# The first four-round removal of a top-k sort, taken back from ScalarE and GpSimd by VectorE

## The chip, the cores and the metric

The kernel runs on one core of a Trainium2 chip. The time is the device time of one execution in microseconds (us); lower is better. The chip has five engines that work at the same time and wait for each other through semaphores: TensorE (PE in the profile, PEld for its weight loads), VectorE (DVE), ScalarE (ACT), GpSimd (POOL), and SyncE (SP), which starts the transfers.

## The reference

The reference is one block of a vision model on 64 images of 3 x 224 x 224: patches are embedded into tokens of 192 features, one linear attention step is added, and then a mixture of 16 experts and a shared one runs on every token. What matters here is the gate of the experts. For each of the 16 experts:

```python
gate_feature = hidden_states * pe[i] @ gate_w + gate_b
gate_weight, gate_idx = jax.lax.top_k(gate_feature, K)      # the 96 largest of 192, in order
gate_weight = jax.nn.softmax(gate_weight, axis=-1)
gathered = jnp.take_along_axis(hidden_states, gate_idx, axis=-1)
y = y + _moe_mlp(gathered * gate_weight, eg_w[i], eu_w[i], ed_w[i])
```

Then come a normalisation, a two-layer perceptron and the residual.

## The kernel before, in words

The 64 x 197 tokens are cut into 99 tiles of 128 tokens. A loop body (`body(k, parity)` on every engine) does three things for three tiles at once: it sorts tile k, it gathers and weighs tile k - 1 and runs its first experts, and it finishes tile k - 2. The bodies for k below 62 also embed one more image each and run its attention; those from 62 on have no image work. I call them **image tiles** and **later tiles**. Bodies 3 to 60 and 63 to 98 lie in two hardware loops with two bodies to a turn, so that every second body (odd k) begins behind the jump of a loop. Bodies 99 and 100 sort nothing.

**The sort (VectorE).** The 16 experts' features `g` are sorted as 8 pairs. A pair takes 12 rounds. Each round finds the eight largest values (line 1587, MAX8), their places (line 1592, FIND_INDEX8) and then removes them from `g`, so that the next round finds the next eight (line 1606, MATCH_REPLACE8), each for both experts of the pair. The last round of a pair removes nothing, which leaves 8 x 11 = 88 removals a tile. `ORDER` writes out the 96 steps of a tile: four rounds of pair 0, four of pair 1, of 2, of 3, then rounds 4 to 7 of the same pairs, then rounds 8 to 11, then the same for pairs 4 to 7. Such a piece of four rounds is a run.

**The removals of the other engines.** 16 of the 88 removals, those that end the first and the second run of each pair (`KILLS`), are not done by VectorE. ScalarE compares the features with the eighth value that was found (`compare`, lines 1208 and 1210), GpSimd adds each feature's place (`add_places`, line 1434), ScalarE turns that into the amount to subtract (`decide`, line 1217), and GpSimd subtracts it from `g` (`apply`, line 1442). Meanwhile VectorE sorts other pairs: it comes back to the pair 12 steps later, and waits there (line 1587) if the subtraction is not done. 

**The stream of the other engines.** They go through 48 rounds a tile, and the table `KILL_ROUNDS` says in which round ScalarE does the comparison of which removal; the addition and the decision follow one round later and the subtraction two rounds later. In each round TensorE broadcasts the indices of one group of 8 tokens (`pair`, lines 955 and 956), ScalarE makes a one-hot mask of them (`marks`, line 1234), TensorE multiplies it with the token's features (`p_cand`, line 968), ScalarE copies that (`cand`, line 1240), GpSimd multiplies (`keep`, line 1467) and TensorE accumulates (line 981). There is one buffer for `pair`, so that TensorE's next broadcast waits for ScalarE's mask. Between these stand the exponentials of the softmax in rounds 0 to 3 (line 1341), the experts' blocks (lines 1017, 1331, 1332, 1462 and 1029), the image's work, the gates of the next tile (lines 943 and 1189), and the conversion of the found indices: ScalarE casts them (lines 1226 and 1228), SyncE sends them on (`terms`, lines 874 and 875), and ScalarE reads the next part of the indices (line 1200) once that transfer has landed.

**Where the streams meet.** VectorE starts a tile with the negated maxima (`nmax`, line 1561), for which ScalarE waits before its first round (line 1200). VectorE waits in step 11 for the sums of ScalarE's exponentials (line 1568), and at the removals of the others. The order of work on each engine is fixed by the code.

Of the kernel before, what the change touches and what calls it, by code (L numbers as in the profile page):

```python
# [36 lines left out]
ROUNDS = K // 8  # L37
# [89 lines left out]
RUN = 4  # L127
ADD_LAG, DECIDE_LAG, APPLY_LAG = 1, 2, 2
ORDER = [(pairs[s // ROUNDS], s % ROUNDS + j) for s in range(0, 2 * ROUNDS, RUN) for pairs in STREAMS for j in range(RUN)]
KILLS = [(pair, r) for pair, r in ORDER if r % RUN == RUN - 1 and r < ROUNDS - 1]  # L130
KILL_ROUNDS = [2, 5, 7, 9, 11, 13, 15, 17, 27, 29, 31, 33, 35, 37, 39, 41]


def after_run(pairs, place):
# [10 lines left out]
FLOAT_ROUND, SPLIT_ROUND, CAST_ROUND = 25, 26, 35  # L145
SORT_INCS = 2 * 2 * ROUNDS * (E // 2) - 2 * len(KILLS)
SPLIT = 3


def wait(engine, semaphore, value):  # L150

    if isinstance(value, int) and value <= 0:
        return
    engine.wait_ge(semaphore, value)
# [378 lines left out]
def phase_b(nc, t, h1_dram, x2_dram, parts_dram, out, held):  # L533

    with ExitStack() as ctx:
# [258 lines left out]
        def sorts(k):  # L794
            return not isinstance(k, int) or k < TILES
# [35 lines left out]
        with nc.Block() as block:  # L831
# [345 lines left out]
            def _(act):  # L1177
# [24 lines left out]
                def compare(k, parity, n):  # L1202

                    pair, r = KILLS[n]
                    act.wait_ge(s_offer, len(KILLS) * k + n + 1)
                    wait(act, s_lost, len(KILLS) * k + n)
                    for i in range(2):
# [5 lines left out]
                def decide(k, n):  # L1213

                    act.wait_ge(s_fate, len(KILLS) * k + n + 1)
                    for i in range(2):
                        op = nc.scalar.activation(fate[:, i, :], fate[:, i, :], ACT.Relu, scale=-HUGE,  # L1217
                                                  bias=limit[:, i:i + 1])
                    op.then_inc(s_lost, 1)

                def cast_index(k, c):

                    n = PARTS * k + c
                    act.wait_ge(s_idx, n + 1)
                    floors = squares[:].rearrange("p a b -> p (a b)").bitcast(F32)
                    nc.scalar.activation(digits[:, 0], floors, ACT.Copy, scale=-1.0 / LO).then_inc(s_cast, 1)
                    act.wait_ge(s_cast, 2 * n + 1)
                    nc.scalar.activation(squares[:], digits[:], ACT.Square).then_inc(s_cast, 1)
# [83 lines left out]
                def body(k, parity):  # L1312
# [4 lines left out]
                    for r in range(UNITS + 1):  # L1317
# [28 lines left out]
                        if sorts(k):  # L1346
                            if r == FLOAT_ROUND:
                                float_index(k, 0)
                            if r == CAST_ROUND:
                                cast_index(k, 0)  # L1350
                            if r - DECIDE_LAG in KILL_ROUNDS:
                                decide(k, KILL_ROUNDS.index(r - DECIDE_LAG))
                            if r in KILL_ROUNDS:
                                compare(k, parity, KILL_ROUNDS.index(r))
                            if r == X_ROUND:
# [51 lines left out]
            def _(pool):  # L1407
                def body(k, parity):
# [21 lines left out]
                    def add_places(n):  # L1430

                        wait(pool, s_kill, n)
                        pool.wait_ge(s_below, len(KILLS) * k + n + 1)
                        nc.gpsimd.tensor_tensor(fate[:], below[:], place[:].unsqueeze(1).to_broadcast([128, 2, D]),  # L1434
# [92 lines left out]
                    for u in range(UNITS + 1):  # L1527
# [9 lines left out]
                        if sorts(k) and SPLIT_ROUND <= u < SPLIT_ROUND + 3:  # L1537
                            split_index(k, 0, u - SPLIT_ROUND)
                        if sorts(k) and u - APPLY_LAG in KILL_ROUNDS:
                            apply(KILL_ROUNDS.index(u - APPLY_LAG))  # L1540
                        if sorts(k) and u - ADD_LAG in KILL_ROUNDS:
# [186 lines left out]
```

## Time and profile before

| | before |
|---|---|
| median of 3 runs | 16899.77 us (16895.98 to 16912.85) |
| the profiled execution | 16896.78 us, its span 16895.0 us |
| VectorE busy | 15966.7 us (95%) |
| ScalarE busy | 13933.4 us (82%) |
| GpSimd busy | 12258.6 us (73%) |
| mean granted clock of TensorE | 0.965 |
| MATCH_REPLACE8 on VectorE (line 1606) | x14256 |
| comparisons on ScalarE (line 1208) | x3168, two to a removal |

The share of busy time is an average over both stages of the kernel. What ended an engine's idle time is told in brackets behind an instruction, and the chain of waits follows the work that ended last back from the end, at each step to what released it. A time in a timeline is the start of an instruction, and the number behind it is how long it took; instructions overlap by a few hundredths of a us to some tenths, so that what one costs is read from the start of the next.

### The profile page before, as it was taken

To read this page: it belongs to the slowest core of one execution; us is meant where nothing else is said; L and a number is where in the kernel's file an instruction comes from. 1 tells how busy PE (TensorE), PEld (TensorE's weight loads), DVE (VectorE), ACT (ScalarE), POOL (GpSimd) and SP (SyncE) were. 2 spreads that over 40 slices of the span, in tenths; PEclk is the share of its full clock that TensorE was granted. 3 is DMA by queue.
4 is the path that set the end of the run, shared out by engine and by line. 5 is a ranking of instruction groups with operands and counts; after the bars stand their busy time and mean duration, and the time that the engine had idled before them with its cause. 6 is when DMAs were issued, how large, how long until landed. Compare 5 with 4: busy or idle time off the path is not lost.

```text
span 16895.0 us, 340565 instructions
## 1 busy us (share of the span) xinstructions
PE 15192.6 (90%) x67356; PEld 8887.7 (53%) x67356; DVE 15966.7 (95%) x86346; ACT 13933.4 (82%) x29645; POOL 12258.6 (73%) x12350
## 2 busy tenths in 40 slices
PE   5999999999999999999999999999898898988988
PEld 2555555555555555555555555555454555545545
DVE  7999999999999999999999999999999999999996
ACT  4888888888888888888888888888888888888887
POOL 3777777777777777777777777777777777777776
PEclk7999999999999999999999999999999999999999
DMA  1000010100000000000000000000000000000000
GB/s 42 20 21 19 19 23 19 22 20 21 20 21 19 23 19 20 21 19 22 20 22 20 21 20 22 16 14 14 15 15 15 14 15 15 15 15 14 15 15 13
DMA packets 751081, 318.60 MB, mean 19 GB/s; under 512 B 583939, under 2 KB 663779, under 8 KB 748323
## 3 DMA queue, kind: packets, MB, share of 16 engines
q1 hardware_dynamic: 748515, 291.90, 8.1%
q14 instruction: 1873, 15.34, 0.3%
q8 instruction: 693, 11.35, 0.3%
HBM read 91.69 MB, written 44.14 MB: 8 GB/s over the span
## 4 chain that ended last, share of the span: by engine, by line
DVE 34%; ACT 26%; PE 24%; issue 12%; DMA 1%; POOL 1%; ACTq 1%; SPq 1%; DVEq 0%; POOLq 0%; another core or an unknown queue 0%
DVE idx L1592 13%; DVE w L1587 11%; DVE g L1606 10%; ACT marks L1234 7%; PE acc L981 6%; ACT cand L1240 5%; PE p_cand L968 4%; ACT fate L1217 3%; PE p_misc L1065 2%; PE p_h L1017 2%; ACT below L1208 2%; PE pair L955 2%; PE p_y L1029 2%; PE p_misc L943 1%; PE pair L956 1%
## 5 line engine op out<-in xcount | busy, mean ns | idle before, releaser
L1467 POOL TENSOR_TENSOR cand<-marks,cand 128x512 f32<-128x512 bf16 x4728 | 5503.7, 1164 | 1701.3 <-ACT cand L1240 1683.2
L1592 DVE FIND_INDEX8 idx<-w,g 128x8 uint16<-128x192 f32 x19008 | 6457.3, 352 | 0.0
L1587 DVE MAX8 w<-g 128x8 f32<-128x192 f32 x19008 | 5782.2, 346 | 343.3 <-POOL g L1442 343.2
L1234 ACT ACTIVATE marks<-pair,slot_bias 128x1024 bf16<-128x1024 f32 x4728 | 5231.8, 1107 | 968.5 <-PE pair L956 967.7
L981 PE MATMUL acc<-cand,gather 128*128 128x512 f32 x9456 | 4899.9, 602 | 358.1 <-ACT gat L1246 340.0
L1606 DVE MATCH_REPLACE8 g<-w,g 128x192 f32<-128x192 f32 x14256 | 4777.6, 343 | 0.0
L968 PE MATMUL p_cand<-marks,xbd 128*128 128x512 bf16 x14184 | 3925.7, 386 | 0.0
L1240 ACT ACTIVATE cand<-p_cand 128x512 f32<-128x512 f32 x4728 | 2793.7, 591 | 73.7 <-PE p_cand L968 73.2
L1442 POOL TENSOR_TENSOR g<-g,fate 128x384 f32<-128x384 f32 x1584 | 1581.7, 999 | 1546.6 <-ACT fate L1217 1542.7
L955 PE MATMUL pair<-terms,pick 128*128 128x512 bf16 x4728 | 1842.0, 390 | 803.4 <-ACT marks L1234 662.6
L981 PEld LDWEIGHTS acc<-cand,gather 128*128 128x128 f32 x9456 | 1779.5, 192 | 1190.7 <-ACT gat L1246 437.8
L968 PEld LDWEIGHTS p_cand<-marks,xbd 128*128 128x128 bf16 x14184 | 1398.5, 99 | 1737.6 <-issue 118.8
L1017 PEld LDWEIGHTS p_h<-gwt,w_gu 96*96 96x96 f32 x12672 | 1547.8, 165 | 887.0 <-issue 505.9
L1017 PE MATMUL p_h<-gwt,w_gu 96*96 96x128 f32 x12672 | 1696.3, 277 | 161.7 <-ACT act L1332 148.0
L956 PE MATMUL pair<-terms,pick 128*128 128x512 bf16 x4728 | 1826.4, 386 | 0.0
L1434 POOL TENSOR_TENSOR fate<-below,place 128x384 f32<-128x384 bf16 x1584 | 1455.4, 919 | 190.9 <-ACT limit L1210 182.5
L1029 PEld LDWEIGHTS p_y<-w_dn,act 96*128 96x128 f32 x6336 | 1124.8, 191 | 766.6 <-issue 644.9
L1208 ACT ACTIVATE below<-g,w 128x192 bf16<-128x192 f32 x3168 | 1266.0, 447 | 147.0 <-DVE idx L1592 28.4
L1592 DVE MATCH_VALUE_LOAD idx<-w,g 128x8 f32 x19008 | 1382.2, 73 | 0.0
L1217 ACT ACTIVATE fate<-fate,limit 128x192 f32<-128x192 f32 x3168 | 1270.1, 457 | 134.9 <-POOL fate L1434 134.7
L1462 POOL TENSOR_TENSOR act<-act 96x256 f32<-96x256 f32 x1782 | 1296.4, 728 | 43.6 <-ACT act L1332 37.6
L955 PEld LDWEIGHTS pair<-terms,pick 128*128 128x128 bf16 x4728 | 458.2, 97 | 1635.8 <-ACT marks L1234 1284.6
(161 smaller groups left out, 17222.7 us busy)
## 6 DMA issues: line engine op xcount, KB each, us to landing
terms<-digits SPq DMA_DIRECT2D x594, 128.0 KB, 2.3
terms<-squares SPq DMA_DIRECT2D x594, 128.0 KB, 2.4
xbd<-parts_scratch SPq DMA_DIRECT2D x4752, 3.0 KB
patches_b<-in_patches SPq DMA_DIRECT2D x62, 591.0 KB, 4.1
xin<-x_scratch SPq DMA_DIRECT2D x100, 96.0 KB, 1.9
xsh<-x_scratch SPq DMA_DIRECT2D x99, 96.0 KB, 2.0
h1t<-h_scratch SPq DMA_DIRECT2D x99, 96.0 KB, 2.0
out_rows<-res SPq DMA_DIRECT2D x99, 96.0 KB, 1.9
```

The costliest lines, as they stand in the source:

```text
L955: nc.tensor.matmul(pair[:, 0, :], pick[:, grp, :], terms[c][:, half, 0, :], start=True, stop=True)
L956: nc.tensor.matmul(pair[:, 1, :], pick[:, grp, :], terms[c][:, half, 1, :], start=True, stop=True)\
L968: mm = nc.tensor.matmul(p_cand[:, u % 2, :], xbd[:, m, u % n].rearrange("p a b -> p (a b)"), marks[u % RING][:, 0, :], start=m == 0, stop= ...
L981: nc.tensor.matmul(acc[:, :], gather[:, first:first + 128], cand[u % DEEP][:], start=grp == 0, stop=grp == last).then_inc(s_acc, 1)
L1017: mm = nc.tensor.matmul(p_h[0:HALF, m * 128:(m + 1) * 128], w_gu[:, e, m * HALF:(m + 1) * HALF], gwt[(e // BATCH) % 2][:, e % BATCH, :], s ...
L1217: op = nc.scalar.activation(fate[:, i, :], fate[:, i, :], ACT.Relu, scale=-HUGE, bias=limit[:, i:i + 1])
L1234: nc.scalar.activation(marks[u % RING][:], pair[:], ACT.Relu, bias=slot_bias[:], scale=-1.0).then_inc(s_hot, 1)
L1240: nc.scalar.activation(cand[u % DEEP][:], p_cand[:, u % 2, :], ACT.Copy).then_inc(s_cs, 1)
L1467: nc.gpsimd.tensor_tensor(cand[u % DEEP][:], marks[u % RING][:, 1, :], cand[u % DEEP][:], ALU.mult).then_inc(s_kept, 1)
L1587: nc.vector.max(tops[i], feats[i]).then_inc(s_sort, 1)
L1592: op = nc.vector.max_index(idx[:, 2 * pair + i, 8 * r:8 * r + 8], tops[i], feats[i])
L1606: nc.vector.match_replace(feats[i], tops[i], feats[i], LOWEST).then_inc(s_sort, 1)
```

## The change

The first entry of `KILLS` goes, and with it the first entry of `KILL_ROUNDS`. It is the removal that ends the first run of pair 0, whose comparison ScalarE did in round 2, its decision in round 3, and whose subtraction GpSimd did in round 4. VectorE now removes those values itself, in step 3 of the tile. The other 15 stay in their rounds.

```diff
-KILLS = [(pair, r) for pair, r in ORDER if r % RUN == RUN - 1 and r < ROUNDS - 1]
-KILL_ROUNDS = [2, 5, 7, 9, 11, 13, 15, 17, 27, 29, 31, 33, 35, 37, 39, 41]
+KILLS = [(pair, r) for pair, r in ORDER if r % RUN == RUN - 1 and r < ROUNDS - 1][1:]
+KILL_ROUNDS = [5, 7, 9, 11, 13, 15, 17, 27, 29, 31, 33, 35, 37, 39, 41]
```

On VectorE, in the fourth step of a body (here one of the image loop; `w` and `idx` take the values and their places, `g` holds the features):

```order
@@ -898,4 +901,5 @@
 L1587 MAX w<-g 128x8 x2
 L1592 MAX_INDEX idx<-w,g 128x8 x2
+L1606 MATCH_REPLACE g<-w,g 128x192 x2
 L1587 MAX w<-g 128x8 x2
 L1592 MAX_INDEX idx<-w,g 128x8 x2
```

One pair of replacements comes in, and the following steps move back by it. On ScalarE, in round 2 of an image body, between the squares of the image's rows (`x_i`) and the copy of the transposed experts' input (`gwt`):

```order
@@ -1282,6 +1265,4 @@
 L1271 ACTIVATE x_i,ssq_i<-h_i,nmu_i 99x192
 L1271 ACTIVATE x_i,ssq_i<-h_i,nmu_i 98x192
-L1208 ACTIVATE below<-g,w 128x192 x2
-L1210 ACTIVATE limit<-idx,half_place 128x2
 L1254 ACTIVATE gwt<-p_misc 96x512
 L1234 ACTIVATE marks<-pair,slot_bias 128x1024
```

Three instructions of the comparison go, and nothing takes their place. On ScalarE, a little further on in the same body, between the activations of an expert's block (`act`) and the next mask:

```order
@@ -1296,5 +1277,4 @@
 L1331 ACTIVATE act<-p_h 96x256
 L1332 ACTIVATE act<-p_h 96x256
-L1217 ACTIVATE fate<-fate,limit 128x192 x2
 L1234 ACTIVATE marks<-pair,slot_bias 128x1024
 L1226 ACTIVATE digits<-squares 128x512
```

The two instructions of the decision go. On GpSimd the addition and the subtraction of this removal go in the same way, and TensorE's instructions are the same as before.

## Rows read from the trace of the kernel before

**Rows 1.** The page: busy time, share of the span and instructions of each engine.
```profile
PE 15192.6 (90%) x67356; PEld 8887.7 (53%) x67356; DVE 15966.7 (95%) x86346; ACT 13933.4 (82%) x29645; POOL 12258.6 (73%) x12350
```

**Rows 2.** The chain of waits from 600 to 10580 us, shares by engine and line.
```profile
by line: issue 17.3%; ACT marks L1234 11.6%; PE acc L981 9.8%; ACT cand L1240 8.5%; PE p_cand L968 5.9%; ACT fate L1217 4.7%; PE p_misc L1065 3.3%; ACT below L1208 2.8%; PE p_h L1017 2.8%; PE pair L955 2.4%; PE p_y L1029 2.3%; PE pair L956 
```

**Rows 3.** The same chain from 10750 to 16587 us.
```profile
by line: DVE idx L1592 36.8%; DVE w L1587 29.0%; DVE g L1606 27.7%; issue 2.5%; ACT marks L1234 0.5%; ACT w L1341 0.5%; POOL cand L1467 0.2%; ACT cand L1240 0.2%; POOL act L1462 0.2%; POOL fate L1434 0.2%; POOL squares L1419 0.2%; ACT L1341
```

**Rows 4.** VectorE's waits, 600 to 10580 us: for whom, us, times, longest us.
```profile
DVE w L1587 <- POOL g L1442: 328.5, 212, 4.1
DVE rtotal L1568 <- ACT w L1341: 204.0, 38, 8.5
```

**Rows 5.** VectorE's waits at removals, 10750 to 16587 us.
```profile
DVE w L1587 <- POOL g L1442: 5.1, 7, 1.3
```

**Rows 6.** ScalarE's wait for VectorE in that later stretch.
```profile
ACT digits L1200 <- DVE nmax L1561: 184.7, 35, 7.0
```

**Rows 7.** The comparisons from 600 to 10580 us: count, duration in ns, first and last.
```profile
L1208 ACT ACTIVATE below<-g,w x1856: 437/447/462, 615.6 to 10562.1; 128x192 bf16<-128x192 f32 x186
```

**Rows 8.** VectorE in a later tile: start us, us, instruction; steps without and with a removal.
```profile
14646.67 0.61 DVE L1587 MAX8 w<-g 128x8 f32<-128x192 f32 x2
...
14647.85 0.60 DVE L1587 MAX8 w<-g 128x8 f32<-128x192 f32 x2
...
14649.67 0.61 DVE L1587 MAX8 w<-g 128x8 f32<-128x192 f32 x2
```

**Rows 9.** ScalarE in an even image tile (k = 28), rounds 2 to 7.
```profile
4924.17 0.80 ACT L1208 ACTIVATE below<-g,w 128x192 bf16<-128x192 f32 x2
...
4925.05 0.59 ACT L1254 ACTIVATE gwt<-p_misc 96x512 f32<-96x512 f32 x1
...
4933.89 0.79 ACT L1217 ACTIVATE fate<-fate,limit 128x192 f32<-128x192 f32 x2
4934.58 1.10 ACT L1234 ACTIVATE marks<-pair,slot_bias 128x1024 bf16<-128x1024 f32 x1
...
4943.32 0.63 ACT L1200 ACTIVATE digits<-idx 128x512 bf16<-128x512 uint16 x1 [1.27 <-DMA terms<-squares]
```

**Rows 10.** Busy us (and instructions) of each engine in that stretch, TensorE's clock.
```profile
4923.20:4943.30 20.10, 15.62 (x68) 8.47 (x67) 19.98 (x110) 18.75 (x43) 9.84 (x12) 1.00 0.12 27
```

**Rows 11.** The chain of waits in the same tile.
```profile
4924.28 0.69 ACT below L1208 x2
...
4934.00 0.68 ACT fate L1217 x2
...
4939.34 3.96 DMA terms<-squares
```

**Rows 12.** GpSimd in the same tile.
```profile
4925.24 0.92 POOL L1434 TENSOR_TENSOR fate<-below,place 128x384 f32<-128x384 bf16 x1 [1.95 <-ACT limit L1210]
...
4934.76 1.00 POOL L1442 TENSOR_TENSOR g<-g,fate 128x384 f32<-128x384 f32 x1 [6.33 <-ACT fate L1217]
```

**Rows 13.** VectorE in the same tile, step 20, the first of pair 1's second run.
```profile
4946.23 0.62 DVE L1587 MAX8 w<-g 128x8 f32<-128x192 f32 x2 [3.06 <-POOL g L1442]
```

**Rows 14.** TensorE in an odd image tile (k = 29), rounds 4 to 7.
```profile
5107.45 0.39 PE L955 MATMUL pair<-terms,pick 128*128 128x512 bf16 x1 [2.41 <-ACT marks L1234]
...
5108.73 1.91 PE L981 MATMUL acc<-cand,gather 128*128 128x512 f32 x2
...
5116.06 0.38 PE L956 MATMUL pair<-terms,pick 128*128 128x512 bf16 x1
```

**Rows 15.** ScalarE in the same odd tile, behind that broadcast.
```profile
5116.77 1.12 ACT L1234 ACTIVATE marks<-pair,slot_bias 128x1024 bf16<-128x1024 f32 x1
5117.94 0.63 ACT L1200 ACTIVATE digits<-idx 128x512 bf16<-128x512 uint16 x1
```

**Rows 16.** Two whole even image tiles, k = 28 and k = 26, columns as in rows 10.
```profile
4908.50:5078.20 169.70, 156.43 (x714) 92.95 (x712) 161.65 (x872) 143.38 (x309) 127.69 (x131) 1.00 0.09 21
4560.70:4733.80 173.10, 160.67 (x714) 95.55 (x713) 161.78 (x872) 144.42 (x311) 128.87 (x133) 0.97 0.09 20
```

## The prediction, as it was made before the run

> **What bounds the kernel now.** I read the busy shares first. VectorE is at 95%, ScalarE at 82%, GpSimd at 73% [rows 1], so by this average a change that gives VectorE more work looks like a loss. An average hides stages, so I then took the chain of waits by stretch. From 10750 to 16587 us, the tiles without an image, VectorE's three sort lines hold 36.8 + 29.0 + 27.7 = 93.5% of it [rows 3]: there VectorE sets the end. From 600 to 10580 us, the image tiles, no VectorE line is among the twelve largest shares; the chain runs through ScalarE, TensorE and issue time, and the lines of the removals are in it, the decision with 4.7% and the comparison with 2.8% [rows 2]. The waits say the same from the other side. In the image stage VectorE waits 328.5 us at removals and 204.0 us for the exponentials [rows 4]; in the later stage it waits 5.1 us at removals [rows 5], and it is ScalarE that waits for VectorE, 184.7 us in 35 tiles, 5.3 us each [rows 6]. So the same edit has two signs: what it adds to VectorE counts in the later tiles, what it takes from ScalarE counts in the image tiles.
>
> How many of each: the image stretch holds 1856 comparisons, 32 a tile, so 58 tiles [rows 7], k = 3 to 60; tile 61 is of the same kind. That makes 59: 29 odd ones behind the loop's jump, and 30 others, which I call even (61 is among them, as no jump stands ahead of it). Tiles 0, 1 and 2 still run at VectorE's pace, as the other engines have little or no gathering behind them. Tiles 62 to 98 are 37 later ones.
>
> **What it adds to VectorE.** A step without a removal takes 14647.85 - 14646.67 = 1.18 us, the next one, with a removal, 14649.67 - 14647.85 = 1.82 us [rows 8]. The removal of a pair costs 0.64 us, its two loads of the values included. In the later tiles this is on the path: 37 x 0.64 = 23.7 us, and 3 x 0.64 = 1.9 us in tiles 0 to 2, together 25.6 us. A little comes back: VectorE arrives 0.64 us later at the removals of the others and ScalarE is 1.57 us earlier (next part), so each of its waits there can fall by 2.2 us; the longest is 1.3 [rows 5], so all 5.1 us go. Later tiles and start: +25.6 - 5.1 = +20.5 us.
>
> In the image tiles the 0.64 us are hidden. In tile 28 VectorE reaches step 20 and waits 3.06 us for GpSimd's subtraction [rows 13]. With the change it comes 0.64 us later and the subtraction 1.57 us earlier: 3.06 - 2.21 = 0.85 us of wait are left. What is late next is still the other engines' stream, by this margin; if it were gone, the excess over it would count.
>
> **What it takes from ScalarE.** In tile 28 the comparison occupies ScalarE from 4924.17 to the next instruction at 4925.05, that is 0.88 us, and the decision from 4933.89 to 4934.58, that is 0.69 us [rows 9]. Together 1.57 us. Is ScalarE the bound there? From 4923.2 to 4943.3 it is busy 18.75 of 20.10 us [rows 10], and of the 1.35 us that are left 1.27 are one wait for the landing of the `terms` transfer [rows 9]. Before that wait it has no gap; both instructions stand on the chain [rows 11]. The transfer starts after ScalarE's own cast, behind which SyncE has nothing else to send, so its landing moves with ScalarE and the wait of 1.27 us stays as it is. An even tile saves the full 1.57 us: 30 x 1.57 = 47.1 us.
>
> An odd tile loses part of it to TensorE where its clock is low. In tile 29 the accumulation takes 1.91 us for two products, and TensorE has no gap from 5107.45 to the broadcast that starts at 5116.06 and ends at 5116.44 [rows 14]. Its start at 5107.45 waits for the mask behind the comparison but ahead of the decision, so this run moves by 0.88 us only and ends at 5115.56. ScalarE's mask, now at 5116.77 [rows 15], would move by 1.57 to 5115.20 and must wait 0.36 us. So an odd tile saves between 1.21 us (clock low there) and 1.57 us (clock high); I take 1.4, the middle, as I saw both kinds: 29 x 1.4 = 40.6 us, ends 35.1 and 45.5.
>
> **What it takes from GpSimd.** Two instructions of 0.92 and 1.00 us a tile. GpSimd waits 1.95 us ahead of the one and 6.33 us ahead of the other [rows 12], so it isn't the bound there and I count nothing; at most it brings the block's product behind the subtraction forward, at no cost from below. The last bodies sort nothing and don't change. No transfer is added or moved past another.
>
> **The sum.** -47.1 - 40.6 + 20.5 = -67.2 us. The profiled execution took 16896.8 us, which gives 16829.6; the median of the three runs is 3.0 us above it, so the forecast is 16833 us, 0.4% faster.
>
> The Trainium skill says something against this change. Its page "Perfetto Trace Analysis", section "Identifying the Most-Contended Engine", has one take the engine with the highest occupancy as the bottleneck and relieve that one first; that is VectorE, and the change loads it. By that rule the first rival below is what comes. The same page's section "Optimization Strategy" lets the most contended engine change between regimes, and the two chains agree with this second sentence.
>
> **The rivals.** (a) VectorE is the bound in all tiles. Each of the 99 tiles that sort pays 0.64 us: +63.4 us, 16963 us. For it speaks the 95% [rows 1]; against it the 532.5 us that VectorE waits in the image stage, 9.2 us a tile [rows 4], far above 0.64. It decides from the point where the waits at the removals in an image tile are below 0.64 us. Chance 0.04.
>
> (b) The landing of the `terms` transfer doesn't move. It landed 3.96 us after the last send in tile 28 [rows 11]. If something else sets that moment, the wait of 1.27 us grows to 2.84 and the even tiles keep nothing: -40.6 + 20.5 = -20.1, 16880 us, chance 0.10. If the odd tiles lose theirs in the same way (there the read at 5117.94 comes right behind the mask [rows 15]), only the cost is left: +20.5, 16920 us, chance 0.03. Against it: in both tiles the send follows the cast.
>
> (c) TensorE's clock. Tile 28 took 169.7 us at a granted clock of 1.00, and tile 26 took 173.1 us at 0.97, with the same work [rows 16]: a tile with spells at the lower level (1.2 instead of 2.4 GHz) costs up to 3.4 us more. TensorE's pauses, such as the 2.41 us at 5107.45 [rows 14], come ahead of such a spell. The change shortens some of its pauses by 0.88 or 0.69 us and shifts all that follows, so the number of tiles with spells may change. Ten tiles fewer are -34 us, 16799 us, chance 0.12; ten more are +34 us, 16867 us, chance 0.08.
>
> **How the numbers follow.** The forecast has 0.63 with a range of its own of 16805 to 16860. Less than 0.2% (34 us) can't be told from no change in this kernel, so faster means below 16866, slower above 16933. Faster: the forecast, the good side of (c) and a quarter of the bad side, 0.62 + 0.12 + 0.02 = 0.76. The same: both sizes of (b), the rest of (c) and a rest of the forecast, 0.10 + 0.03 + 0.06 + 0.01 = 0.20. Slower: (a), 0.04. The range for 8 of 10 reaches to the good side of (c) and a little over the first size of (b): 16790 to 16888.
>
> **What the profile of the changed kernel would show.** MATCH_REPLACE8 x14454 (198 more) and comparisons x2970. VectorE's three sort lines still over 90% of the chain in the later tiles, and absent from its large shares in the image tiles. A later tile 0.64 us longer. ScalarE's wait for the maxima in the later tiles longer by 2.2 us each, so some 260 instead of 184.7 us. In the image stage, VectorE's wait at removals down by 2.2 us in an even tile and by 0.7 in an odd one (there the exponentials, for which it waits in step 11, come 0.88 us earlier and take the rest), so from 328.5 to about 245 us, and the wait for the exponentials from 204 to about 160. The wait for `terms` in even tiles still near 1.3 us; near 2.8 it is (b). The even image tiles without low clock at 168.1 instead of 169.7 us. I am wrong in the main point if an image tile isn't shorter at equal clock, or if VectorE's waits there are gone.

## The result

The changed kernel takes 16833.7 us (median of 6 runs, 16824.4 to 16843.2), the kernel before 16897.9 us (6 runs, 16887.6 to 16912.9). The ratio is 0.9964 with a 95% interval of 0.9954 to 0.9974: 64 us, 0.4% faster. The forecast was 16833 us with a range of 16790 to 16888. A second group of runs gave 16837.7 and a ratio of 0.9969 (0.9958 to 0.9981). One execution in all was in a slow state (31469.5 us at a granted clock of 0.546, of the kernel with the change in image tiles alone); it is not in that kernel's median.

The page of the kernel after, the line that answers to [rows 1]: busy time, share of the span and instructions of each engine; behind it the two instructions that moved, with their count, busy us, mean ns of one, and the idle time before them.

```profile
PE 15050.1 (89%) x66115; PEld 8885.2 (53%) x67356; DVE 16032.5 (95%) x86742; ACT 13784.3 (82%) x29150; POOL 12063.7 (72%) x12152
...
L1606 DVE MATCH_REPLACE8 g<-w,g 128x192 f32<-128x192 f32 x14454 | 4836.6, 342 | 0.0
...
L1208 ACT ACTIVATE below<-g,w 128x192 bf16<-128x192 f32 x2970 | 1186.8, 447 | 146.9 <-DVE idx L1592 28.5
```

VectorE is 66 us busier than in [rows 1], ScalarE 149 us and GpSimd 195 us less busy; the engine with the highest share got more work and the kernel got faster. The counts are those of the edit: x14454 removals and x2970 comparisons.

The chain of waits of the kernel after, from 600 to 10550 us and from 10700 to 16524 us, answers to [rows 2, 3].

```profile
by line: issue 17.7%; ACT marks L1234 11.2%; PE acc L981 8.9%; ACT cand L1240 8.3%; PE p_cand L968 5.2%; ACT fate L1217 4.2%; PE p_misc L1065 3.1%; PE pair L956 2.6%; DVE idx L1592 2.4%; PE p_h L1017 2.3%; ACT below L1208 2.2%; PE p_y L1029
by line: DVE idx L1592 38.4%; DVE w L1587 30.3%; DVE g L1606 29.4%; issue 1.3%; DVE carrier L1619 0.1%; DVE rtotal L1568 0.1%; DVE nmax L1561 0.0%; DVE rstd_b L1572 0.0%; POOL squares L1419 0.0%; DVEq L1560 0.0%; DVE carrier L1632 0.0%; DVE
```

In the later tiles VectorE's three sort lines now hold 98.1% (93.5% before). In the image tiles ScalarE's decision and comparison have fallen from 4.7 and 2.8% to 4.2 and 2.2%, and a VectorE line (2.4%) shows among the large shares for the first time. All of VectorE's lines together hold 6.1% of this chain over tiles 3 to 61, where they held nothing before; so here and there an image tile now waits for VectorE.

VectorE's waits of the kernel after, from 600 to 10550 us (for whom, us, times, longest us), against [rows 4]; the last two rows are its wait in the loop's jump and a new one.

```profile
DVE w L1587 <- POOL g L1442: 245.5, 175, 3.0
DVE rtotal L1568 <- ACT w L1341: 159.9, 28, 9.0
DVE nmax L1561 <- remote: 73.1, 28, 2.8
DVE g L1606 <- issue: 12.7, 28, 1.1
```

Where the time went is read from the starts of VectorE's first instruction of a tile. These are tiles 3, 62 and 98 (start us, us, instruction), first of the kernel before, then of the one after.

```profile
600.00 1.00 DVE L1561 TENSOR_SCALAR nmax<-w 128x16 f32<-128x16 f32 x1 [0.23 <-DVE idx L1592]
...
10747.47 1.00 DVE L1561 TENSOR_SCALAR nmax<-w 128x16 f32<-128x16 f32 x1 [0.23 <-DVE idx L1592]
```

```profile
598.10 0.98 DVE L1561 TENSOR_SCALAR nmax<-w 128x16 f32<-128x16 f32 x1 [0.22 <-DVE idx L1592]
...
10662.24 0.81 DVE L1561 TENSOR_SCALAR nmax<-w 128x16 f32<-128x16 f32 x1 [0.23 <-DVE idx L1592]
...
16524.57 0.17 DVE L1561 TENSOR_SCALAR nmax<-w 128x16 f32<-128x16 f32 x1 [0.23 <-DVE idx L1592]
```

The 59 image tiles (3 to 61) took 10147.5 us before and 10064.1 after, 83.4 less. Tiles 62 to 97 took 5839.7 us before (tile 98 started at 16587.2) and 5862.3 after, 22.6 more. The edit has both signs, and the first is larger.

### The profile page after: what moved, and what is told of

Read it like the earlier page. It is cut to its first block, busy times and chain, and to the rows that moved or that the text cites. A ratio compares the mean times of both kernels' runs of the same rounds, so it can differ in the third digit from the quotient of the medians.

```text
span 16834.8 us, 338735 instructions
## 1 busy us (share of the span) xinstructions
PE 15050.1 (89%) x66115; PEld 8885.2 (53%) x67356; DVE 16032.5 (95%) x86742; ACT 13784.3 (82%) x29150; POOL 12063.7 (72%) x12152
## 4 chain that ended last, share of the span: by engine, by line
DVE 41%; ACT 23%; PE 21%; issue 11%; DMA 1%; ACTq 1%; POOL 1%; SPq 1%; DVEq 0%; POOLq 0%; another core or an unknown queue 0%
DVE idx L1592 16%; DVE w L1587 13%; DVE g L1606 12%; ACT marks L1234 7%; PE acc L981 5%; ACT cand L1240 5%; PE p_cand L968 3%; ACT fate L1217 3%; PE p_misc L1065 2%; PE pair L956 2%; PE p_h L1017 2%; PE p_y L1029 1%; ACT below L1208 1%; PE p_misc L943 1%; PE p_h L1010 1%
## 5 line engine op out<-in xcount | busy, mean ns | idle before, releaser
L1234 ACT ACTIVATE marks<-pair,slot_bias 128x1024 bf16<-128x1024 f32 x4728 | 5229.4, 1106 | 989.9 <-PE pair L956 986.0
L1606 DVE MATCH_REPLACE8 g<-w,g 128x192 f32<-128x192 f32 x14454 | 4836.6, 342 | 0.0
L1442 POOL TENSOR_TENSOR g<-g,fate 128x384 f32<-128x384 f32 x1485 | 1480.3, 997 | 970.8 <-ACT fate L1217 965.9
L956 PE MATMUL pair<-terms,pick 128*128 128x512 bf16 x4665 | 1805.9, 387 | 283.3 <-ACT marks L1234 166.5
L955 PE MATMUL pair<-terms,pick 128*128 128x512 bf16 x3706 | 1440.4, 389 | 581.5 <-ACT marks L1234 474.6
L1434 POOL TENSOR_TENSOR fate<-below,place 128x384 f32<-128x384 bf16 x1485 | 1362.5, 917 | 33.9 <-ACT limit L1210 25.7
L1217 ACT ACTIVATE fate<-fate,limit 128x192 f32<-128x192 f32 x2970 | 1191.5, 457 | 143.2 <-POOL fate L1434 140.5
L1208 ACT ACTIVATE below<-g,w 128x192 bf16<-128x192 f32 x2970 | 1186.8, 447 | 146.9 <-DVE idx L1592 28.5
L1029 PE MATMUL p_y<-w_dn,act 96*128 96x192 f32 x6336 | 1294.3, 326 | 2.7 <-POOL act L1462 2.7
```

What stands on the lines that cost most here:

```text
L956: nc.tensor.matmul(pair[:, 1, :], pick[:, grp, :], terms[c][:, half, 1, :], start=True, stop=True)\
L1029: mm = nc.tensor.matmul(p_y[:, 0:D], act_s[b % 2][:, 0, f * 128:(f + 1) * 128], wd, start=b == 0 and f == 0, stop=b == BLOCKS - 1 and f == 1)
L1234: nc.scalar.activation(marks[u % RING][:], pair[:], ACT.Relu, bias=slot_bias[:], scale=-1.0).then_inc(s_hot, 1)
L1606: nc.vector.match_replace(feats[i], tops[i], feats[i], LOWEST).then_inc(s_sort, 1)
```

## The experiments

Five groups of runs were made, each with the kernel before beside it: 16897.9, 16916.7, 16889.2, 16887.0 and 16890.1 us. So a median is compared with others of its group, or by its ratio. The two columns of stages are from one profiled execution and are worked out as above; that execution can stand off the median of its kernel, most in "ScalarE keeps its work" (15 us under it) and "one more pair on VectorE" (13 us above it); seven kernels that differ in nothing that was expected to touch the image tiles' time spread there from 10059 to 10077 us, so less than some 15 us in that column says nothing. The later column repeats within some 7 us.

| kernel | tiles 3 to 61 | tiles 62 to 97 | median | ratio (95%) |
|---|---|---|---|---|
| before | 10147.5 | 5839.7 | 16897.9 | |
| changed | 10064.1 | 5862.3 | 16833.7 | 0.9964 (0.9954 to 0.9974) |
| group 2: ScalarE keeps its work | 10132.1 | 5860.9 | 16915.7 | 0.9998 (0.9989 to 1.0007) |
| GpSimd keeps its work | 10059.1 | 5858.8 | 16828.8 | 0.9950 (0.9936 to 0.9963) |
| no removal | 10071.4 | 5837.4 | 16817.5 | 0.9942 (0.9929 to 0.9956) |
| one more pair on VectorE | 10085.2 | 5884.2 | 16868.0 | 0.9970 (0.9958 to 0.9981) |
| group 3: changed, again | 10069.9 | 5860.7 | 16837.7 | 0.9969 (0.9958 to 0.9981) |
| change in image tiles alone | 10063.3 | 5837.2 | 16813.6 | 0.9956 (0.9943 to 0.9969) |
| and a second removal there | 10044.2 | 5837.4 | 16793.2 | 0.9945 (0.9933 to 0.9958) |
| reciprocal earlier | 10076.5 | 5856.0 | 16835.6 | 0.9969 (0.9958 to 0.9981) |
| group 4: tiny pair on VectorE | 10054.7 | 5872.3 | 16841.2 | 0.9972 (0.9962 to 0.9983) |
| second removal, fewer waits | 10050.9 | 5837.6 | 16792.1 | 0.9942 (0.9928 to 0.9955) |
| changed, fewer waits | 10060.2 | 5862.8 | 16834.3 | 0.9969 (0.9957 to 0.9980) |
| group 5: third removal there | 9996.5 | 5844.1 | 16752.6 | 0.9921 (0.9907 to 0.9934) |

**ScalarE keeps its work.** The edit of the changed kernel (the spare tiles' declarations are left out here, and in the cuts below):

```diff
+ if r == 3:
+     for i in range(2):
+         nc.scalar.activation(spare_f[:, i, :], place[:], ACT.Relu, scale=-HUGE, bias=half_place[:])
+ if r == 2:
+     for i in range(2):
+         nc.scalar.activation(spare_b[:, i, :], place[:], ACT.Sign, scale=-1.0, bias=half_place[:])
+     nc.scalar.activation(spare_l[:], place[:, 0:2], ACT.Identity, scale=HUGE / WIDE, bias=half_place[:])
```

> The changed kernel, with five ACTIVATEs on spare tiles added to ScalarE in rounds 2 and 3 of every sorting tile, of the same functions and sizes as the comparison and the decision that it was relieved of (0.88 and 0.69 us); no other engine reads or waits for them. Theory of the forecast (image tiles last as long as ScalarE, later tiles as long as VectorE): some 59 image tiles get their 1.2 to 1.57 us back, later tiles nothing, so 16834 + 83 = about 16917, some 20 us slower than the kernel before, since VectorE's added removal in the later tiles stays. Rival 1 (the gain came from GpSimd's two passes or from the chain of four engines around a removal that is gone): nothing comes back, 16834. Rival 2 (half and half): near 16875.

Measured: 16915.7 us, 87 more than the kernel of the same group in which GpSimd keeps its work instead. The image tiles took 10132.1 us, 68 more than in the changed kernel; the later ones 5860.9, 1.4 less. So the gain came from ScalarE's 1.57 us and rival 1 is out. One part of the expectation was missed: this kernel should have been some 20 us slower than the kernel before, and its ratio is 0.9998 (0.9989 to 1.0007). By stages some 15 of the 83 us did not come back, which is that column's scatter; the profiled execution is itself 15 us under the median. No run tells whether part of the gain stayed.

**GpSimd keeps its work.**

```diff
+ if sorts(k) and u in (3, 4):
+     twice = place[:].unsqueeze(1).to_broadcast([128, 2, D])
+     if u == 4:
+         pool.wait_ge(s_spare, 1)
+     nc.gpsimd.tensor_tensor(spare[:], twice, twice, (ALU.add, ALU.subtract)[u - 3]).then_inc(s_spare, 1)
...
```

> The changed kernel, with two TENSOR_TENSORs of 128x384 on a spare tile added to GpSimd in rounds 3 and 4 of every sorting tile (0.92 and about 1.0 us, as the two passes that it was relieved of); no other engine waits for them. Theory of the forecast: GpSimd's two passes lay beside other work, so the time stays at 16834, within 10 us. Rival (GpSimd's time in a tile's first rounds sets when its products and so the marks come, and that was the gain): 59 image tiles get up to 1.4 us each back, 16834 + 83 = 16917.

Measured: 16828.8 us, and 10059.1 and 5858.8 us by stages, all at the changed kernel's level. GpSimd's two passes (0.83 us each here, 0.92 and 1.00 in the kernel before) cost nothing where they stood.

**No removal.**

```diff
...
- elif r:
+ elif r and (pair, r - 1) != (0, 3):
...
- if r < ROUNDS - 1 and (pair, r) not in KILLS:
+ if r < ROUNDS - 1 and (pair, r) not in KILLS and (pair, r) != (0, 3):
```

> The changed kernel without the removal that the change gave to VectorE (pair 0, round 3): neither VectorE nor the other two engines do it, so this part of the computation is left out. Theory of the forecast: VectorE's 0.64 us lie on the path in the 37 later tiles alone, so 24 us less, 16810, and the image tiles take as long as in the changed kernel. Rival (VectorE sets the image tiles too, now that ScalarE is lighter): 0.64 us in each of 98 tiles, 16834 - 63 = 16771.

Neither VectorE nor the other engines do this removal here, so the result is not that of the reference. Measured: 16817.5 us, where 16810 was expected; it is 11 us under the kernel of the same group in which GpSimd keeps its work, and 16 under the changed kernel of the first group. By stages the later tiles took 25.0 us less than in the changed kernel, which is 36 x 0.69, and the image tiles 10071.4, no less. That is the forecast's answer: VectorE's added work is paid for in the later tiles, and no gain in the image tiles shows. The medians agree in the direction, at half to two thirds of the size.

**One more pair on VectorE**, in step 3, into a spare tile.

```diff
+ for n in range(1 if step == 3 else 0):
+     for i in range(2):
...
+         nc.vector.match_replace(spare[:, i, :], tops[i], feats[i], LOWEST).then_inc(s_sort, 1)
...
```

> The changed kernel with one more pair of MATCH_REPLACE8 on VectorE in the same step, into a spare tile (2 x 0.34 us, with its two waits): the added cost doubled. Theory of the forecast: hidden in the image tiles, where VectorE still waited 0.85 us or more at its removals in the shortest tile read, and 37 x 0.68 = 25 us in the later tiles: 16859. Rival (VectorE is at its limit in the image tiles already): 98 x 0.68 = 67 us, 16901.

Measured: 16868.0 us, 39 more than the kernel of the group in which GpSimd keeps its work, where 25 were expected and 67 by the rival. The later tiles took 21.9 us more than in the changed kernel, and the image tiles 21 more too, where nothing was expected and the rival had 40; the profiled execution is 13 us above the median, so part of these 21 is its own. Something else had moved: VectorE's wait in the loop's jump. Its waits in this kernel, from 600 to 10550 us:

```profile
DVE w L1588 <- POOL g L1443: 214.4, 169, 2.3
DVE nmax L1562 <- issue: 135.0, 28, 5.1
DVE rtotal L1569 <- ACT w L1342: 122.3, 28, 6.7
```

VectorE stands 4.8 us at a jump here, and 73.1 / 28 = 2.6 in the changed kernel. That is a price that no row of the instruction itself shows.

**A tiny pair on VectorE**: the same two instructions, over 8 elements.

```diff
- nc.vector.match_replace(spare[:, i, :], tops[i], feats[i], LOWEST).then_inc(s_sort, 1)
+ nc.vector.match_replace(spare[:, i, 0:8], tops[i], tops[i], LOWEST).then_inc(s_sort, 1)
```

> As the kernel with one more pair of removals on VectorE in step 3, but over 8 elements instead of 192, so that VectorE's program is as long and its time nearly that of the changed kernel. That kernel took 16868, and VectorE waited 135.0 us in 28 loop jumps of the image stage where the changed kernel waited 73.1. Theory A (the jump costs more because the loop's program is longer): the 135 us come here too, and the time is about 16860. Theory B (the jump costs more because VectorE comes to it later): 73 us as in the changed kernel, and 16834 + 98 x 0.1 us at most, 16834 to 16844.

Its waits of VectorE, from 600 to 10550 us:

```profile
DVE w L1588 <- POOL g L1443: 227.2, 175, 2.7
DVE nmax L1562 <- issue: 138.5, 28, 5.5
DVE rtotal L1569 <- ACT w L1342: 100.5, 28, 4.3
```

Each theory was half right. The jump costs 4.9 us with little work added, so it came with the four instructions more in each of the body's two tiles (two loads and two replacements), and not with the time at which VectorE arrives. But the time is 16841.2 and the image tiles took 10054.7, nothing more: of the 65 us more in jumps 59 came off the wait for the exponentials, 159.9 to 100.5. So in this kernel the longer jump cost the image tiles nothing. The later tiles took 11.6 us more than in group 3's changed kernel, 0.32 a tile and not 0.1 as I had put it. What the 0.68 us of the full pair cost in the image tiles beside such a jump (31 us by the two stage columns, 15 by the medians less the later tiles' difference) is at the edge of what these runs can tell.

The Trainium skill's page "Advanced Engine Details and Errata", section "Control Flow Timing", gives some 51 ns for an unconditional branch and 108 ns for a comparing one. The rows above have 2.6 and 4.8 us of standing between the last instruction of one pass and the first of the next. Where a tile begins without a jump, VectorE stands 0.23 us before the same instruction, so the jump adds some 2.4 and 4.6 us. Here the measurement decides; how much of it is the branch itself, no run separates.

**Changed, again.**

> The changed kernel as it is, beside the other kernels of this group and on their chip, as the level that they are compared with. If the chip alone made the difference between the two groups of runs of the kernel before (16898 and 16917), the changed kernel stands 0.36% under that of before here too, and some microseconds of its level move with the chip. If the kernel after the change is less sensitive to the chip than the one before, the ratio moves towards 0.995.

Measured: 16837.7 us, ratio 0.9969, 4 us above the first group. This is the level for group 3.

**The change in image tiles alone.** The list of groups that ScalarE and GpSimd remove is made to hang on the stage, and the counts of the semaphores with it:

```diff
+ DROPPED = (0,)
+ def kills_at(k):
+     return [n for n in range(len(KILLS)) if not (with_image(k) and n in DROPPED)]
...
```

> The change made in the image tiles alone: in tiles with an image stage VectorE removes the group of pair 0, round 3 (15 groups stay with ScalarE and GpSimd), in the later tiles ScalarE and GpSimd do as before the change (16 groups). Theory of the forecast: the image tiles keep their gain (10064 us for tiles 3 to 61), the later tiles go back to 5840 from 5862, so 23 us less than the changed kernel, about 16811. Rival (what decides is where VectorE's program is fetched or the pace of TensorE's clock, not which engine removes): the later tiles stay at 5862 or the image tiles lose part of their gain, 16834 or more.

Measured: 16813.6 us, 24.1 less than the changed kernel of its group (expected 23). The image tiles stay at 10063.3, the later ones go back to 5837.2. This kernel holds both halves of the forecast in one: each stage can be had with its own sign.

**A second removal in the image tiles** (`DROPPED = (0, 1)`).

> As split_0, and in the image tiles the next group (pair 1, round 3) goes to VectorE as well. Theory of the forecast: ScalarE gets another 1.57 us shorter in each of 59 image tiles, VectorE 0.64 us longer; VectorE still waits 4.2 us a tile for removals on average in the changed kernel (245.5 us over 58 tiles), so 1.57 x 30 + 1.3 x 29 = 85 us less than split_0, 16811 - 85 = 16726. Rival (VectorE becomes the bound of the even tiles, where its margin was least, 0.85 us at the tile read): of the 1.57 us 0.2 are left in even tiles, 1.3 in odd ones, 16811 - 44 = 16767; if its jump costs it more as well (2.2 us in each of 28, as with one more pair of removals), no gain is left: 16811 or more.

Measured: 16793.2, 20.4 us less instead of 85. VectorE's waits, from 600 to 10550 us:

```profile
DVE w L1611 <- POOL g L1465: 216.7, 118, 3.4
DVE nmax L1584 <- issue: 135.7, 28, 5.3
DVE rtotal L1591 <- ACT w L1364: 82.0, 28, 4.5
```

The jumps are at 4.8 us again: here too the body has four instructions more in each tile than the changed kernel's. That was the second half of the rival, and it came. But in the kernel with the tiny pair such jumps cost the image tiles nothing, and a second thing changed, which neither theory had: TensorE's granted clock. From 600 to 10550 us it is 0.98 with one removal moved and 0.97 with two; over tiles 3 to 61, worked out to a third place, 0.977 and 0.972, and 0.971 in the next kernel. The two tiles of [rows 16] differ by 0.03 in clock and 3.4 us, so 0.005 over 10044 us is worth, as an estimate, some 33 us: about half of what is missing. No run holds the clock fixed, so that share stays an estimate.

**The same with fewer waits**: the second of two equal waits for a removal is dropped, alone and in the changed kernel.

```diff
  if (pair, r - 1) in kills:
-     dve.wait_ge(s_kill, kills.index((pair, r - 1)) + 1)
+     if i == 0:
+         dve.wait_ge(s_kill, kills.index((pair, r - 1)) + 1)
```

> As split_01 (two removals on VectorE in the image tiles, none more in the later ones; 16793 us, 135.7 us in 28 jumps), with the second of each two equal waits of VectorE for a removal dropped: the order holds by the first, and VectorE's program gets shorter by one wait in each of 14 or 16 steps of a tile. Theory A (length of the program): the jumps take 73 us again, and of the 62 us some 45 to 60 are gained, 16735 to 16750; with it the 85 us that split_01 was expected to bring come out. Theory B (VectorE's time, or where TensorE's clock falls): the jumps stay at 135 us and the time at 16793, within 10.

> The changed kernel with the same waits dropped, to price that edit by itself. Both theories: its jumps are at 73 us already, so 16837, within 10; if each dropped wait saves VectorE a step of its queue where it sets the tile (15 x 36 waits of some 0.02 us in the later tiles), up to 10 us less.

Measured: 16792.1 and 16834.3 us, and the jumps at 137.7 and 72.8 us in 28, as without the edit. Dropping those waits changes neither time nor jump. Theory B's numbers came. But if a wait takes no place in VectorE's program, the edit made it no shorter, and then it says nothing on theory A; whether a wait has a place of its own in VectorE's program at all, no run here shows.

**A third removal in the image tiles** (`DROPPED = (0, 1, 2)`).

> As split_01, and in the image tiles the third group (pair 2, round 3) goes to VectorE too: ScalarE does 3 x 1.57 us less than before the change in each of 59 image tiles, VectorE 3 x 0.64 us more. Of the first group's 92 us ScalarE kept some 68 to 85, its waits for TensorE in the image stage rose from 1368 to 1409 us; of the second it kept 20 (10064 to 10044) and those waits rose to 1475. Theory A (behind ScalarE the next limit of the image tiles is TensorE, which doesn't get lighter): the third gives less than the second, 0 to 15 us, 16780 to 16793, and ScalarE's waits for TensorE rise by 60 us or more again. Theory B (VectorE is what stopped the second, by its 0.64 us a tile and its longer jumps): 38 us slower, about 16830, VectorE's waits for removals and exponentials (217 and 82 us) used up. Theory C (ScalarE sets the tile still, the second's shortfall was the jump alone, paid once): 60 to 85 us less, 16710 to 16735.

Measured: 16752.6 us, ratio 0.9921, and none of the three theories has it: 40.6 us less than with two (another group, but the kernels before differ by 1.0 us), where A had 0 to 15, B a loss and C 60 to 85. The stage took 47.7 us less. VectorE's waits, from 600 to 10550 us:

```profile
DVE rtotal L1591 <- ACT w L1364: 127.5, 28, 5.8
DVE w L1611 <- POOL g L1465: 89.5, 58, 2.9
DVE nmax L1584 <- remote: 70.6, 28, 2.8
```

Eight instructions more in each tile than the changed kernel, and the jump is back at 2.5 us. So it isn't that a longer body costs more: four more cost 2.2 us a jump, eight more nothing. B is wrong; VectorE still has waits at removals, 89.5 us. A's number is wrong. Over the 59 image tiles ScalarE's busy time fell by 260 us against the kernel before and its waits rose by 109, which leaves the 10147.5 - 9996.5 = 151 us that they got shorter. What rose are the waits for TensorE: summed from 600 to 10550 us, 1396 us before, 1409 with one removal moved, 1475 with two and 1607 with three. So TensorE takes a growing share of each removal, as A had it, but the third still paid. The chain of waits says the same: TensorE's lines hold 38.0% of it over tiles 3 to 61 before, 34.1% with one removal moved, 42.0% with two and 53.9% with three, ScalarE's 40.9, 38.0, 38.0 and 31.3%, and VectorE's nothing with two or three. The first shares with two, from 600 to 10550 us, and with three, to 10500 us:

```profile
by line: issue 18.1%; ACT marks L1257 11.4%; PE acc L1004 10.8%; ACT cand L1263 8.4%; PE p_cand L991 6.6%; ACT fate L1240 4.2%; PE p_h L1040 3.4%; PE p_misc L966 3.4%; PE p_misc L1088 3.3%; PE pair L979 3.2%; PE p_y L1052 2.5%; ACT below L1
by line: PE acc L1004 14.3%; issue 13.8%; PE p_cand L991 9.2%; ACT marks L1257 9.1%; ACT cand L1263 7.0%; PE p_h L1040 5.1%; PE p_misc L966 3.8%; PE pair L978 3.6%; PE p_y L1052 3.5%; PE p_misc L1088 3.4%; PE pair L979 3.3%; ACT fate L1240 
```

This is the fastest kernel of the study.

**The reciprocal earlier.** `MOMENT_STEP = 55` instead of 57. In the later tiles of the changed kernel ScalarE's waits, from 10700 to 16520 us, were these:

```profile
ACT digits L1200 <- DVE nmax L1561: 170.2, 35, 7.1
...
ACT ynt L1384 <- PE p_misc L1037: 34.5, 26, 1.7
...
ACT mid L1391 <- PE p_misc L1045: 23.2, 31, 2.8
```

> The changed kernel with VectorE's reciprocal for a tile's last norm two steps earlier (step 55 instead of 57). In the later tiles of the changed kernel ScalarE waited 34.5 and 23.2 us for the transposes behind that norm, which it had not before, and only 174 us for the new tile's start, where the forecast had about 260. Theory: the reciprocal came too late for a ScalarE that arrives earlier; with it earlier the 58 us of waits move to the tile's end (the wait for the next tile's first instruction of VectorE rises from 174 towards 230) and the time stays at 16834, as VectorE sets the later tiles. Rival (those waits lengthen the later tiles): 5 to 10 us less, 16826.

Measured: 16835.6 us, where the changed kernel of the group has 16837.7: no difference. The same view of this kernel:

```profile
ACT digits L1200 <- DVE nmax L1561: 179.0, 35, 7.0
...
ACT below L1208 <- DVE idx L1592: 75.4, 85, 1.4
```

The waits for the transposes are gone, so they did hang on the reciprocal. But they did not move to the tile's end: they stand at the comparisons now, where ScalarE waits for VectorE's eight largest. The edit reaches the image tiles too: there VectorE now waits 170.4 us from 600 to 10550 us for ScalarE's deviation ahead of the reciprocal (line 1572), where it waited nothing, and its waits for the exponentials and at removals are 61.5 and 186.8 us instead of 159.9 and 245.5. In the kernel where ScalarE keeps its work the same view has next to nothing of either:

```profile
ACT digits L1203 <- DVE nmax L1574: 184.8, 35, 7.0
...
ACT mid L1404 <- PE p_misc L1048: 4.7, 27, 0.2
```

## Why the prediction was right, and where it was not

**The two signs.** Right, and shown: with ScalarE's work kept, 68 of the image tiles' 83 us come back (87 us by the medians of the group); without the removal, the later tiles take 25 us less, all of the 22.6 us that the change had added to them; with the change in one stage alone, each has its own.

**VectorE's term.** 0.64 us for the removal of a pair. Steps of the kernel after in a later tile, the fourth of which had no removal before:

```profile
14413.34 0.61 DVE L1587 MAX8 w<-g 128x8 f32<-128x192 f32 x2
14415.17 0.61 DVE L1587 MAX8 w<-g 128x8 f32<-128x192 f32 x2
14416.99 0.61 DVE L1587 MAX8 w<-g 128x8 f32<-128x192 f32 x2
```

Each step with it takes 1.83 and 1.82 us, where [rows 8] had 1.18 without and 1.82 with. For the 36 tiles 23.0 us were due, less what came back at the removals. That was put at all of the 5.1 us of [rows 5]; 3.5 came back, the rest 1.6 stayed. In its place the 17 loop jumps of these tiles cost 3.0 us more (47.6 to 50.6), which the forecast did not have. 23.0 - 3.5 + 3.0 = 22.5, measured 22.6. The jump's 3 us are gone again in the kernels with 16 groups in these tiles (47.2), but the kernel without the removal has 51.7 with as many VectorE instructions as before, and the one where ScalarE keeps its work has 47.8 with the changed kernel's, so VectorE's count doesn't explain it; that stays open. The agreement to 0.1 us is closer than the 7 us of scatter of that column, so the removal's 23 us is shown and the two small terms are not. The start was put at +1.9 us and took 1.9 less (tile 3 starts at 598.10 against 600.00): in tiles 0 to 2 VectorE was not the only bound.

**ScalarE's term, even tiles.** Tile 24 is one at full clock, as [rows 16] has tile 28: 168.0 us against 169.7, the predicted 168.1 (columns as in [rows 10]). It is the only even image tile that still shows a clock of 1.00; the kernel before had eight, of 167.2 to 170.0 us, so this rests on one tile.

```profile
4177.80:4345.80 168.00, 154.97 (x701) 92.94 (x712) 162.23 (x877) 141.71 (x304) 125.60 (x129) 1.00 0.10 21
```

**The wait for `terms`** is still there, and so is VectorE's first wait at a removal, in the same tile:

```profile
4210.81 0.63 ACT L1200 ACTIVATE digits<-idx 128x512 bf16<-128x512 uint16 x1 [1.18 <-DMA terms<-squares]
```

```profile
4213.72 0.62 DVE L1587 MAX8 w<-g 128x8 f32<-128x192 f32 x2 [0.71 <-POOL g L1442]
```

The landing moved with ScalarE's cast (1.18 us; 2.84 would have been rival (b)), and of the 3.06 us in [rows 13] 0.71 are left, where 0.85 were worked out.

**Even and odd.** The prediction put 1.57 us on an even tile and 1.4 on an odd one, together 47.1 + 40.6 = 87.7 us. How the measured gain splits hangs on where a tile is taken to begin. By VectorE's starts an odd tile fell from 173.09 to 172.41 us, 0.7, and an even one from 170.86 to 168.69, 2.2; that looks like two opposite misses. But VectorE doesn't set these tiles, and its start moves against ScalarE's stream. Tile 25 of the kernel after is the plain case: VectorE's first instruction stands 0.08 us ahead of the last copy (L1246) of ScalarE's tile 24, and the wait before that copy is counted to tile 25:

```profile
4345.79 0.17 DVE L1561 TENSOR_SCALAR nmax<-w 128x16 f32<-128x16 f32 x1 [2.62 <-remote]
...
4345.87 0.60 ACT L1246 ACTIVATE gat<-acc 128x512 f32<-128x512 f32 x1 [2.82 <-PE acc L981]
```

At the start of an odd tile that copy lies ahead of VectorE's start in 5 of 30 cases before and in none after. Taken from one such copy of ScalarE to the next, an odd tile fell from 174.98 to 173.63 us, 1.35, and an even one from 168.90 to 167.48, 1.42. So the odd term (1.21 to 1.57, taken at 1.4) held, and what came out too large is the step "an even tile saves the full 1.57 us", by 0.15 us a tile or some 4 us in all. ScalarE's busy time fell by 1.65 us a tile in both, and its waits rose by 0.30 in an odd and 0.23 in an even one: in the odd ones at the broadcasts (L1234, 8.96 to 9.38) and in its own jump, in the even ones at the decision (L1217) and the last copy, 0.18 each. Such amounts are within the 15 us (0.25 us a tile) by which kernels alike differ here, and between the changed kernel and the one where ScalarE keeps its work the same marks give 1.8 us for an odd tile and 0.4 for an even one. So the sum over the tiles is shown, and the split between the two kinds is not. Two of these waits in the rows of the stretch, with the jump, before and then after:

```profile
ACT marks L1234 <- PE pair L956: 525.3, 356, 3.0
...
ACT gat L1246 <- PE acc L981: 152.6, 58, 2.6
...
ACT digits L1200 <- issue: 78.2, 28, 3.7
```

```profile
ACT marks L1234 <- PE pair L956: 542.5, 367, 2.3
...
ACT gat L1246 <- PE acc L981: 160.3, 59, 2.8
...
ACT digits L1200 <- issue: 87.1, 28, 4.0
```

**ScalarE's wait in the later tiles.** "Longer by 2.2 us each, so some 260 instead of 184.7 us": measured 170.2. This step failed. ScalarE's waits in tiles 62 to 97 did rise, from 871.0 to 934.8 us in all, but it met a wait inside the tile before it met the one at the end: 34.5 + 23.2 = 57.7 us for the transposes behind the reciprocal. Two other profiles of the changed kernel's order have 48.2 and 64.4 us there (the changed kernel again, and the one with fewer waits), so the size is known to some 8 us either way. With the reciprocal earlier it waits 75.4 us at the comparisons instead. In these kernels the spare time of an engine that follows another by several links in a tile came out at the first link that was short; the wait at the tile's end was 170 to 189 us in all of them. It cost nothing, since VectorE sets the end there.

**VectorE's waits in the image tiles.** Predicted some 245 and 160 us, measured 245.5 and 159.9. The mechanism is there too: the wait at removals fell by 2.3 us in an even tile and 0.6 in an odd one, where 2.2 and 0.7 were predicted. That the totals meet to half a microsecond is luck: the changed kernel's second profile has 244.3 and 166.4, the one with fewer waits 257.0 and 145.1.

**VectorE absent from the large shares of the image stage's chain.** Missed: its lines hold 6.1% over tiles 3 to 61. The price can't be large, as the kernel without the removal has nothing of VectorE on that chain and its image tiles are no shorter (10071.4 us).

**GpSimd** at nothing: shown, by the kernel in which it keeps its work.

**The rivals.** (a), VectorE as the bound everywhere, is out by the missing change of the image tiles without the removal. (b) is out by the wait for `terms`. (c): the granted clock of the whole run was 0.965 before and after, and 0.98 in the image stretch of both, so the time at the lower level hardly changed. Its spread over the tiles did: of the even image tiles 8 showed 1.00, 10 showed 0.99 and 11 showed 0.97 before, and 1, 17 and 11 (these at 0.98) after; of the odd ones 10 showed 0.95 or less before and 3 after. Worked out to a third place the image tiles had 0.976 and 0.977; by the price of [rows 16] that is, as an estimate, some 9 us of the 83, which the sum did not hold.

By the Trainium skill's page "Perfetto Trace Analysis", section "Identifying the Most-Contended Engine", VectorE at 95% was to be relieved first; here loading it gained 0.4%, and loading it with three removals in the image tiles 0.8% (ratio 0.9921). Its section "Optimization Strategy", which lets the most contended engine change between regimes, is what the two chains show.

## What to carry to other kernels

Read the chain by stage before costing a move between engines: a busy share of 95% over the whole did not stand against giving that engine work where it waited 9 us a tile. Where the stages have opposite signs, make the choice hang on the stage; the part that lost 22 us here was to be had back by one list (16813.6 against 16837.7), and then the move could go three times as far, to 16752.6. Expect an engine's freed time to stop at its first short link, not at the end of the tile. And where engines run against each other by some microseconds, measure a tile by the engine that sets its length: by VectorE's starts the gain seemed to lie in the even tiles, by ScalarE's it lay in both.

## What the runs showed that I had not expected

The price of VectorE's loop jump hangs on how many instructions its body has, but not in one direction: 2.6 us at the body of the changed kernel (73.1 us in 28 jumps), 4.8 to 4.9 with four instructions more in each of the two tiles (135.0, 138.5, 135.7 and 137.7 us in four kernels, whether the added work was 0.68 or 0.32 us, or 0.64 in exchange for ScalarE's), and 2.5 with eight more (70.6 us). Nor does the count alone decide: with the reciprocal earlier and the changed kernel's number of instructions it is 82.0 us in 28. Where the body's end or its start lies in the program is the natural guess; no run here varies that alone, so it stays a guess. An added instruction in a loop can so lengthen VectorE's standing at the jump by several times its own time. Whether that reaches the kernel's time is another matter: in one kernel nearly all of 65 us of it vanished in another wait, and in the kernel with two removals it came along with 65 us of gain that did not appear. Of those 65 us the lower clock is some 33 by the estimate above; how much of the rest is the jump's and how much TensorE's is not settled.
